# Building the count matrix of a graph in units of 128 edges and spans of 8 rows

## The chip, the cores and the metric

The kernel runs on one core of a Trainium2 chip. The metric is the device time of one execution in microseconds (us). The core has five engines that run their own instruction streams: TensorE (PE in the profile), VectorE (DVE), ScalarE (ACT), GpSimd (POOL) and SyncE (SP).
## The reference

Two rounds of a graph layer and a mixture-of-experts layer on 3125 nodes with 256 features and 50000 edges sorted by destination. What the change touches is the first graph layer, which is called twice with the same edges:

```
def gcn_conv(x, W, b, src, dst, num_nodes):
    h = x @ W
    loop = jnp.arange(num_nodes, dtype=src.dtype)
    s = jnp.concatenate([src, loop])
    d = jnp.concatenate([dst, loop])
    deg = jax.ops.segment_sum(jnp.ones_like(d, dtype=h.dtype), d, num_segments=num_nodes)
    dinv = jnp.where(deg > 0, jax.lax.rsqrt(deg), 0.0)
    norm = dinv[s] * dinv[d]
    msg = h[s] * norm[:, None]
    out = jax.ops.segment_sum(msg, d, num_segments=num_nodes)
    return out + b
```

The kernel computes the sum over edges as a product with a dense matrix of counts: entry (source, destination) is the number of edges between the two.

## The kernel before

The count matrix `adj` (BF16 numbers, 25 blocks of 128 sources by 25 blocks of 128 destination rows, here called virtual rows, as a few padding rows are put between them) is built from one-hots. The edges are cut into 196 units of UE=256 edges, two chunks of 128. The 3200 virtual rows are cut into WN=200 spans of WIN=16 rows, called windows. A step is one unit paired with one window that it reaches; there are WK=396 steps. For each chunk of a step, VectorE makes two one-hot matrices with 128 edges on the partitions: `OHS` (the source's low 7 bits, 128 columns) and `KEYS` (the source's block and the row within the window, KW=25*16=400 columns). TensorE multiplies them and adds 128x400 counts into the window's PSUM bank. Eight banks of 512 columns form a ring; a product of a zero matrix with `start=True` clears a bank ahead of its use, and ScalarE copies two finished windows at a time into `adj`.

What sets the order is written out by hand:

- VectorE, L1629 to L1637, a loop of 33 iterations with six pairs of operations in each. A pair is L1634 (four one-hots `OHS`, two steps) and L1636 (four one-hots `KEYS`). There are HOT=3 buffers; each pair waits on `step_ps` for TensorE to have read the buffer it overwrites.
- TensorE, L1129 to L1152, a loop of the same 33 iterations, with six blocks m in each. A block waits for `hot_key` (L1133/L1134) and `hot_src`, sets the PSUM addresses from registers (L1135), issues two products (L1139), a clear (L1143), two products and a clear. The bank numbers of a step come from registers, which are loaded from a table `RG` in SBUF: four loads in an iteration, of 4 (L1145, L1147) and 8 registers (L1149, L1151).
- ScalarE, L892 to L897, waits for `step_ps`, takes bank and destination from registers, and copies two windows (L896), 198 times. Its registers come 12 at a time from L889 and L890, in the last round 6 at a time.

Ahead of the loop VectorE computes the table of steps: which unit and window each step has (L1533 to L1536, TensorE's L1085 and L1087, then L1555 to L1587), the node degrees (L1593, L1594) and three-part splits of the features (L1619, L1624). Behind it TensorE multiplies `adj` with the features (L1193), which waits until the last window has been copied.

Of the kernel before, what the change touches and what calls it, by code (L numbers as in the profile page):

```python
# [5 lines left out]
ALU = mybir.AluOpType  # L6
# [69 lines left out]
WIN = 16  # L76
WN = VB * P // WIN
HOT = 3
PER = 4 * HOT
WK = -(-(UT + WN) // PER) * PER  # L80
KW = NB * WIN
ABLK = NB * P
MEMW = 53200
LINE = 4
DONE = WK // 2 + 3
CONSTS = 22
# [33 lines left out]
def build(nc, a, out):  # L120
# [3 lines left out]
    with ExitStack() as ctx:  # L124
# [44 lines left out]
        zeros = sb("zeros", [P, KW], BF16, at=place[0] - 2 * HID)  # L169
        place[0] += 2 * HID - KW // 2  # L170
# [12 lines left out]
        OHS = sb("OHS", [P, HOT, 4, P], BF16, at=spare)  # L183
# [15 lines left out]
        KEYS = sb("KEYS", [P, HOT, 4, KW], BF16, at=second)  # L199
        SLO = sb("SLO", [P, WK, 2, 2], F16)  # L200
        KEYH = sb("KEYH", [P, WK, 2, 2], F16)
        RG = sb("RG", [P, WK + 2 * LINE], I32, at=row())
# [6 lines left out]
        SF2 = sb("SF2", [P, 2, UE])  # L209
        DF2 = sb("DF2", [P, 2, UE])  # L210
        S2 = sb("S2", [P, 2, WK])
        SRCI = sb("SRCI", [P, WK, 2], I32)
        SLI = sb("SLI", [P, WK, 2], I32)
        TMPK = sb("TMPK", [P, WK, 2])
        FARK = sb("FARK", [P, WK, 2])
        WKF = sb("WKF", [P, WK])
        WI = sb("WI", [P, WK], I32)
        iotaV = sb("iotaV", [P, VB * P])
        CMPV = sb("CMPV", [P, 2, VB * P], BF16)
        CMPD = sb("CMPD", [P, 2, NPAD], BF16)  # L220
        EL2 = sb("EL2", [P, 2], I32)
# [3 lines left out]
        tlo2 = sb("tlo2", [P, 2])  # L225
        thi2 = sb("thi2", [P, 2])
# [15 lines left out]
        LT = sb("LT", [P, GB, UE])  # L242
        XL = sb("XL", [P, NB, D])
        XTL = sb("XTL", [P, 2, NPAD])
# [7 lines left out]
        KEYF = sb("KEYF", [P, WK, 2], at=keyAt)  # L252
        assert place[0] <= keyAt + 4 * UE
# [186 lines left out]
        units_ps = sem("units_ps")  # L440
        deg_ready = sem("deg_ready")
# [236 lines left out]
        def _(pool):  # L678
# [12 lines left out]
            pool.iota(DV[:, :], [[P, NB]], base=0, channel_multiplier=1, allow_small_or_imprecise_dtypes=True).then_inc(consts, 1)  # L691
            pool.iota(iotaH[:, :], [[1, KW]], base=0, channel_multiplier=0, allow_small_or_imprecise_dtypes=True).then_inc(consts, 1)
# [10 lines left out]
            pool.wait_ge(consts, 18)  # L703
# [130 lines left out]
        def _(act):  # L834
# [6 lines left out]
            act.wait_ge(consts, CONSTS)  # L841
            act.wait_ge(var_ready, 1)
# [38 lines left out]
            def window_pair(bank, to):  # L881
                return (adj[:, to:to + ABLK] if isinstance(to, int) else adj[:, bass.ds(to, ABLK)]).rearrange("p (h v) -> p h v", h=NB)[:, :, 0:2 * WIN].rearrange("p h (w v) -> p h w v", w=2),                     flat[:, bass.ds(bank, 1024)].rearrange("p (w n) -> p w n", w=2)[:, :, 0:KW].rearrange("p w (h v) -> p h w v", h=NB)

            EV = PER // 2
            regs = [act.alloc_register(f"act_w{u}") for u in range(4 * EV)]
            for i in range(WK // PER):
                if i % 2 == 0:
                    n = min(2 * EV, WK // 2 - i * EV)
                    act.load(regs[0:n], RG[64:65, i * EV:i * EV + n])  # L889
                    act.load(regs[2 * EV:2 * EV + n], RG[96:97, i * EV:i * EV + n])  # L890
                for u in range(EV):
                    bank = act.snap(regs[i % 2 * EV + u], min_val=0, max_val=6 * 512)  # L892
# [174 lines left out]

        @block.tensor
        def _(pe):
            pe.sem_inc(step_ps, 4)  # L1070
            pe.sem_inc(window_out, 2)
            pe.wait_ge(consts, CONSTS)
            pe.wait_ge(units_ready, 1)
# [55 lines left out]
            with pe.Fori(0, WK // PER) as i:  # L1129
                for m in range(2 * HOT):  # L1130
# [3 lines left out]
                    for u in range(2):  # L1134
# [6 lines left out]
                        if u == 0:  # L1141
                            pe.wait_ge(window_out, i * (2 * HOT) + (m + 1))
# [1046 lines left out]
```

## Time and profile before

| | us |
|---|---|
| median of 3 runs | 1864.05 (1864.01 to 1864.28) |
| the profiled execution | 1866.42 |
| its span | 1864.7 |
| the loop that builds the count matrix | about 92 to 341 of the span |

In the profile an engine is busy while it computes. What the sequencer does is not counted as busy and is seen only when one asks for the instructions of a line. PEclk is the clock that TensorE was granted, as a share of the full one.

### The profile page before, as it was taken

The page shows a single profiled execution, that of the slowest core. Times are in us where ns is not written, and L with a number is a line of the kernel's source. Part 1 is how long each engine was busy: PE and PEld are TensorE (multiplying, and loading weights), DVE is VectorE, ACT ScalarE, POOL GpSimd, SP SyncE. Part 2 cuts the span into 40 slices and gives each one's busy share as a digit, 9 for nine tenths or more (in the row PEclk, how much of TensorE's full clock was granted, in tenths as well). Part 3 has the DMA queues.
Part 4 walks back from the last instruction along what each step waited for, and adds up shares of the span by engine and source line. Part 5 has one row for each costly group of instructions (what it writes and reads, how often), then busy time and mean ns, then how long its engine had stood idle before and what let it go on. Part 6 is the DMA issues. An engine that isn't in the chain of part 4 may idle for free.

```text
span 1864.7 us, 26488 instructions
## 1 busy us (share of the span) xinstructions
PE 1456.1 (78%) x7421; PEld 954.8 (51%) x7422; DVE 1009.8 (54%) x2089; ACT 573.9 (31%) x1253; POOL 712.1 (38%) x773
## 2 busy tenths in 40 slices
PE   3499999999988899993256666667676977389997
PEld 2344444565655566672123333334333566389997
DVE  5899999577245743434224444444444639623332
ACT  0666666200000323331122333333233514122222
POOL 5200000122233001114756666666666416057764
PEclk8799999999999999996567777777777968589999
DMA  4000000000200200002433333333333002468885
GB/s 131 26 27 0 0 0 0 1 1 7 70 10 1 66 1 12 24 14 80 109 83 94 93 91 92 94 92 94 91 85 94 7 24 102 149 175 207 216 212 128
DMA packets 80564, 130.61 MB, mean 70 GB/s; under 512 B 16408, under 2 KB 49845, under 8 KB 80324
## 3 DMA queue, kind: packets, MB, share of 16 engines
q0 software_dynamic: 31712, 71.66, 15.5%
q10 hardware_dynamic: 15848, 29.56, 5.2%
q1 hardware_dynamic: 32892, 28.00, 4.8%
q8 instruction: 57, 0.93, 0.2%
q14 instruction: 55, 0.45, 0.1%
HBM read 110.38 MB, written 18.80 MB: 69 GB/s over the span
## 4 chain that ended last, share of the span: by engine, by line
PE 58%; DVE 12%; issue 11%; another core or an unknown queue 7%; ACT 5%; DMA 4%; POOL 2%; ACTq 1%; POOLq 1%; DVEq 0%; SPq 0%
PE ps L1349 11%; PE ps L1193 11%; PE ps L1139 9%; PE ps L1255 4%; PE ps L1269 4%; PE ps L1143 4%; PE ps L1354 3%; DMA out_dram<-mem 3%; ACT mem L985 3%; PE ps L1467 2%; PE ps L1481 2%; PE ps L1288 1%; PE ps L1394 1%; PE ps L1316 1%
## 5 line engine op out<-in xcount | busy, mean ns | idle before, releaser
L771 POOL DMA_INDIRECT mem<-table,mem x391 | 372.6, 953 | 201.2 <-issue 101.5
L1349 PE MATMUL ps<-mem 128*128 x832 | 325.0, 488 | 6.8 <-issue 1.8
L985 ACT ACTIVATE mem<-ps x416 | 162.0, 390 | 373.1 <-PE ps L1349 158.4
L1354 PE MATMUL ps<-mem 128*128 128x264 bf16 x416 | 135.3, 325 | 168.5 <-issue 93.0
L740 POOL TENSOR_SCALAR mem<-mem 128x128 f32<-128x128 f32 x100 | 71.8, 730 | 466.6 <-ACT mem L898 283.2
L1193 PE MATMUL ps<-mem 128*128 128x384 bf16 x1250 | 219.5, 332 | 7.2 <-DMA mem<-L_gnn_b_dram 3.8
L1139 PE MATMUL ps<-mem 128*128 128x400 bf16 x792 | 202.6, 337 | 28.5 <-DVE mem L1636 13.2
L1349 PEld LDWEIGHTS ps<-mem 128*128 128x128 f32 x832 | 156.0, 233 | 76.9 <-issue 59.5
L1636 DVE TENSOR_TENSOR mem<-mem 128x1600 bf16<-128x1600 f16 x198 | 194.2, 981 | 0.0
L896 ACT ACTIVATE mem<-ps x198 | 165.9, 838 | 81.4 <-PE ps L1139 74.4
L1354 PEld LDWEIGHTS ps<-mem 128*128 128x128 bf16 x416 | 45.6, 110 | 249.9 <-issue 234.8
L1193 PEld LDWEIGHTS ps<-mem 128*128 128x128 f16 x1250 | 125.2, 101 | 90.9 <-issue 4.6
L1947 DVE TENSOR_TENSOR mem<-mem,ps 128x1024 f32<-128x1024 f32 x98 | 113.0, 1215 | 101.5 <-ACT mem L1006 77.7
L1143 PE MATMUL ps<-mem 128*128 128x400 bf16 x396 | 131.9, 333 | 0.0
L1139 PEld LDWEIGHTS ps<-mem 128*128 128x128 bf16 x792 | 64.0, 97 | 123.8 <-issue 94.3
L1467 PE MATMUL ps<-mem 128*128 128x128 f32 x896 | 113.4, 281 | 4.6 <-DVE mem L2148 2.9
L1467 PEld LDWEIGHTS ps<-mem 128*128 128x128 f32 x896 | 111.3, 197 | 10.4 <-DVE mem L2148 4.1
L818 POOL DMA_INDIRECT out_dram<-mem x56 | 88.8, 1585 | 67.1 <-DMA out_dram<-mem 36.1
L761 POOL DMA_INDIRECT table_d<-mem x25 | 26.3, 1053 | 226.6 <-ACT mem L922 221.2
L1066 ACT ACTIVATE mem<-ps,mem 128x128 f32<-128x128 f32 x224 | 64.2, 368 | 147.0 <-PE ps L1467 81.3
L1481 PE MATMUL ps<-mem 128*128 x448 | 106.0, 380 | 0.0
L1255 PE MATMUL ps<-mem 128*128 128x512 f32 (+1 forms) x224 | 90.0, 551 | 5.9 <-ACT mem L944 4.3
(451 smaller groups left out, 1972.3 us busy)
## 6 DMA issues: line engine op xcount, KB each, us to landing
mem<-L_ffn_W_dram ACTq DMA_DIRECT2D x56, 512.0 KB
mem<-table,mem POOLq DMA_INDIRECT x395
mem<-x_dram SPq DMA_DIRECT2D x8, 640.0 KB, 8.8
mem<-L_ffn_W_dram SPq DMA_DIRECT2D x4, 1024.0 KB, 7.2
table<-mem SPq DMA_DIRECT2D x6, 528.0 KB
out_dram<-mem SPq DMA_DIRECT2D x6, 512.0 KB
xn_d<-mem SPq DMA_DIRECT2D x6, 512.0 KB, 3.0
mem<-L_ffn_W_dram SPq DMA_DIRECT2D x4, 512.0 KB, 5.6
```

The lines of the kernel that those rows point to most:

```text
L771: pool.indirect_dma_start(ring[:, t % RING, :], None, table3[:, :], bass.IndirectOffsetOnAxis(ap=IDX[:, t:t + 1], axis=0)).then_inc(row_in ...
L896: act.activation(*window_pair(bank, to), ACT.Copy).then_inc(window_out, 1)
L985: act.activation(Uf[:, bass.ds(to, ROW)], flat[:, bass.ds(bank, ROW)], ACT.Copy).then_inc(st_out, 1)
L1139: ins = pe.matmul(flat[:, bass.ds(bank, KW)], OHS[:, h, c, :], KEYS[:, h, c, :], start=False, stop=False, skip_group_check=True)
L1143: pe.matmul(flat[:, bass.ds(clear, KW)], zeros[:, 0:P], zeros[:, :], start=True, stop=False, skip_group_check=True)
L1193: ins = pe.matmul(ps[:, (n * VB + v) % 2, 0:3 * HID], adj[:, v * ABLK + hi * P:v * ABLK + (hi + 1) * P], HS[n][:, hi, :, :].rearrange("p t ...
L1255: ins = pe.matmul(ps[:, f % 2, 0:CH[c] * P], W1E[:, k, j, f * P:(f + 1) * P], XT[:, j, C0[c] * P:(C0[c] + CH[c]) * P], start=(j == 0), sto ...
L1349: pe.matmul(flat[:, bass.ds(bank, ROW)], OH[:, q % 2, s, :], ringW[:, bass.ds(slot, ROW)], start=False, stop=False, skip_group_check=True) ...
L1354: pe.matmul(flat[:, bass.ds(clear, ROW)], zeroG[:, 0:P], zeroG[:, :], start=True, stop=False, skip_group_check=True)
L1467: ins = pe.matmul(ps[:, 2 + j % 2, f * P:(f + 1) * P], W1T[:, j % 2, k, f * P:(f + 1) * P], XSTT[:, j % 2, k, :], start=(k == 0), stop=(k ...
L1481: ins = pe.matmul(ps[:, 4 + j % 2, 0:D], HTT[:, j % 2, c, :], W2A[c].rearrange("p e d -> p (e d)")[:, bass.ds(e * D, D)], start=(c == 0), ...
L1636: dve.tensor_tensor(KEYS[:, h, :, :].rearrange("p c (n e) -> p c n e", e=2), iotaH[:, :].rearrange("p (n e) -> p n e", e=2).unsqueeze(1).b ...
```

## The change

A unit has 128 edges (half of a DMA row of 256, HE=128), and a window has 8 virtual rows. A step is one chunk now. There are WK = 2*196 + 400 = 792 steps, KW = 25*8 = 200 columns in a one-hot `KEYS`, and two windows share a bank, 256 columns apart (SLOTW). VectorE makes the one-hots of GS=6 steps in one pair of operations, 18 steps in an iteration of the loop, so the loop has 44 iterations of three pairs. TensorE issues one product of 200 columns per step and one clear of 456 columns per two steps, in a loop of 44 iterations with three groups of six steps. The slot of each step, and for every two steps the bank to clear and the number of copies to wait for, come from registers; each group loads the registers of the next one, 6, 3 and 3 of them. ScalarE copies four windows at once, 100 times.

The table of steps is computed for 792 steps with other instructions: sources and destinations are split into low and high bits that BF16 holds exactly, a product of BF16 numbers replaces one of F32 numbers, and the tables of registers are shorter.

The core of the diff:

```diff
-WIN = 16
+HE = UE // 2
+WIN = 8
 WN = VB * P // WIN
+SLOTW = 256
+QW = 4
 HOT = 3
-PER = 4 * HOT
-WK = -(-(UT + WN) // PER) * PER
+GS = 6
+GP = GS // 2
+PER = GS * HOT
+WK = 2 * UT + WN
+WH = WK // 2
 KW = NB * WIN
+ZW = SLOTW + KW
...
+            for q in range(NQUAD):
+                if q % EV == 0:
+                    fetch_ends(q // EV + 1)
+                if q < NQUAD - 1:
+                    act.reg_alu(least, regs[q % (2 * EV)], 1, ALU.max)
+                    act.wait_ge(step_ps, act.snap(least, min_val=1, max_val=WH + HOT * GP))
...
-            pe.load(regs[0:front], RG[0:1, 0:front])
-            pe.load(regs[PER:PER + front], RG[32:33, 0:front])
+            least = pe.alloc_register("pe_least")
+            slots, clears, outs = regs[0:PER], regs[PER:PER + HOT * GP], regs[PER + HOT * GP:2 * PER]
+
+            def fetch_group(h, at):
+                where = (lambda n: slice(0, n)) if at is None else (lambda n: bass.ds(at * n, n))
+                pe.load(slots[h * GS:(h + 1) * GS], RG[0:1, where(GS)])
+                pe.load(clears[h * GP:(h + 1) * GP], RG[32:33, where(GP)])
+                pe.load(outs[h * GP:(h + 1) * GP], RG[64:65, where(GP)])
+
+            fetch_group(0, None)
             with pe.Fori(0, WK // PER) as i:
-                for m in range(2 * HOT):
-                    h = m % HOT
-                    pe.wait_ge(hot_src[h], i * 2 + (m // HOT + 1))
-                    pe.wait_ge(hot_key[h], i * 2 + (m // HOT + 1))
-                    for u in range(2):
-                        bank = pe.snap(regs[2 * m + u], min_val=0, max_val=7 * 512)
-                        clear = pe.snap(regs[PER + 2 * m + u], min_val=0, max_val=7 * 512)
-                        for j in range(2):
-                            c = 2 * u + j
-                            ins = pe.matmul(flat[:, bass.ds(bank, KW)], OHS[:, h, c, :], KEYS[:, h, c, :], start=False, stop=False, skip_group_check=True)
...
-                        pe.matmul(flat[:, bass.ds(clear, KW)], zeros[:, 0:P], zeros[:, :], start=True, stop=False, skip_group_check=True)
...
+                for h in range(HOT):
+                    pe.wait_ge(hot_src[h], i + 1)
+                    pe.wait_ge(hot_key[h], i + 1)
+                    for m in range(GP):
+                        for u in range(2):
+                            c = 2 * m + u
+                            slot = pe.snap(slots[h * GS + c], min_val=0, max_val=15 * SLOTW)
+                            ins = pe.matmul(flat[:, bass.ds(slot, KW)], OHS[:, h, c, :], KEYS[:, h, c, :], start=False, stop=False, skip_group_check=True)
                         ins.then_inc(step_ps, 1)
...
+                        clear = pe.snap(clears[h * GP + m], min_val=0, max_val=7 * 512)
+                        pe.reg_alu(least, outs[h * GP + m], 1, ALU.max)
+                        pe.wait_ge(window_out, pe.snap(least, min_val=1, max_val=DONE))
+                        pe.matmul(flat[:, bass.ds(clear, ZW)], zeros[:, 0:P], zeros[:, :], start=True, stop=False, skip_group_check=True)
+                        if m == 0:
+                            fetch_group((h + 1) % HOT, i * HOT + (h + 1))
...
+                for h in range(HOT):
+                    dve.wait_ge(step_ps, i * (HOT * GP) + GP * (h + 1))
+                    at = bass.ds(i * PER + GS * h, GS)
```

The order in which TensorE's instructions stand, first the start of an iteration before: one block of two steps and the first register load. A MATMUL row holds the weight load too. ISA is a bundle of register operations that the sequencer carries out, REGISTER_ALU a single one, TENSOR_LOAD a load of registers from SBUF; waits are not printed.

```order
L1135 ISA
L1139 MATMUL ps<-mem 128x400 x2
L1142 ISA
L1143 ISA
L1143 MATMUL ps<-mem 128x400
L1135 ISA
L1139 MATMUL ps<-mem 128x400 x2
L1143 ISA
L1143 MATMUL ps<-mem 128x400
L1145 ISA
L1145 TENSOR_LOAD mem
```

The same place on TensorE now: the first two steps of a group of six and the loads behind them.

```order
L1185 ISA
L1186 MATMUL ps<-mem 128x200
L1185 ISA
L1186 MATMUL ps<-mem 128x200
L1188 ISA
L1191 ISA
L1191 MATMUL ps<-mem 128x456
L1173 ISA
L1173 TENSOR_LOAD mem
L1174 ISA
L1174 TENSOR_LOAD mem
L1175 ISA
L1175 TENSOR_LOAD mem
```

Each product has a bundle of its own now, each clear has two, and every group of six steps has three loads with three bundles, where an iteration of twelve steps of twice the edges had four.

On VectorE the loop that makes the one-hots stood like this before, one pair:

```order
L1634 ISA
L1634 TENSOR_TENSOR mem<-mem 128x512
L1636 ISA
L1636 TENSOR_TENSOR mem<-mem 128x1600
```

And now, one pair of the same loop:

```order
L1679 ISA
L1679 TENSOR_TENSOR mem<-mem 128x768
L1681 ISA
L1681 TENSOR_TENSOR mem<-mem 128x1200
```

The pair has 1968 elements in place of 2112, and there are 132 pairs in place of 198.

## Rows read from the trace of the kernel before

**Rows 1.** Busy time by stretch: length, then each engine's busy time (instructions), clock, DMA.
```profile
93.00:98.60 5.60, 5.00 (x16) 2.27 (x17) 5.04 (x9) 2.51 (x3) 0.00 (x0) 0.50 0.00 0
102.00:340.00 238.00, 222.69 (x1152) 98.26 (x1150) 237.29 (x389) 160.84 (x193) 0.00 (x0) 1.00 0.02 5
```

**Rows 2.** The one-hots' two lines: duration min/median/max in ns, first and last start.
```profile
L1634 DVE TENSOR_TENSOR mem<-mem x198: 406/415/427, 92.0 to 337.6; 128x512 bf16<-128x512 f16 x198
...
L1636 DVE TENSOR_TENSOR mem<-mem x198: 973/981/987, 92.4 to 337.9; 128x1600 bf16<-128x1600 f16 x198
```

**Rows 3.** PE sequencer's instructions in the loop, by line, same columns.
```profile
L1129 PEldq FUSED_REGOPS  x33: 50/50/50, 80.8 to 333.0; - x33
L1129 PEldq ALU_OP  x33: 32/32/32, 101.3 to 340.1; - x33
L1129 PEldq COMPARE_BRANCH  x33: 76/208/242, 101.4 to 340.2; - x33
...
L1133 PEldq EVENT_SEMAPHORE  x198: 51/51/51, 93.4 to 339.4; - x198
...
L1135 PEldq FUSED_REGOPS  x396: 56/56/56, 93.5 to 339.9; - x198
...
L1142 PEldq ALU_OP  x165: 32/32/42, 94.9 to 339.7; - x165
...
L1143 PEldq FUSED_REGOPS  x396: 37/37/37, 93.7 to 340.0; - x198
```

**Rows 4.** PE's register loads and their address bundles: 4 registers (L1145), 8 (L1149).
```profile
L1145 PEldq FUSED_REGOPS  x33: 65/65/65, 94.2 to 333.9; - x33
L1145 PEldq TENSOR_LOAD <-mem x33: 331/335/862, 94.3 to 334.0; - x33
...
L1149 PEldq FUSED_REGOPS  x33: 51/51/51, 97.8 to 337.2; - x33
L1149 PEldq TENSOR_LOAD <-mem x33: 587/592/595, 97.9 to 337.3; - x33
```

**Rows 5.** A load of 8 and the waits at L1133, 286 to 288 us.
```profile
L1151 PEldq TENSOR_LOAD <-mem x1: 594/594/594, 286.8 to 286.8; - x1
...
L1133 PEldq EVENT_SEMAPHORE  x2: 51/51/51, 286.0 to 287.4; - x2
```

**Rows 6.** ACT's register loads: 12 (L889), 6 (L889's last), 8 (L1053), 8 (L973).
```profile
L889 ACTq TENSOR_LOAD <-mem x17: 759/782/985, 92.1 to 331.9; - x17
...
L889 ACTq TENSOR_LOAD <-mem x1: 759/759/759, 331.9 to 331.9; - x1
...
L1053 ACTq TENSOR_LOAD <-mem x7: 537/547/719, 1627.0 to 1817.5; - x7
...
L973 ACTq TENSOR_LOAD <-mem x104: 712/722/735, 914.5 to 1498.7; - x104
```

**Rows 7.** Order of time, 285 to 288 us and the loop's end: start, length, instruction.
```profile
285.93 0.98 DVE L1636 TENSOR_TENSOR mem<-mem 128x1600 bf16<-128x1600 f16 x1
...
286.69 0.50 PE L1139 MATMUL ps<-mem 128*128 128x400 bf16 x2
...
287.04 0.33 PE L1143 MATMUL ps<-mem 128*128 128x400 bf16 x1
...
341.59 1.67 PE L1193 MATMUL ps<-mem 128*128 128x384 bf16 x9 [0.76 <-ACT mem L898]
```

**Rows 8.** ACT's copies of two windows, by line.
```profile
L896 ACT ACTIVATE mem<-ps x198: 837/837/841, 94.2 to 339.3; - x198
```

**Rows 9.** Table of steps ahead of the loop: DVE's instructions in order of time.
```profile
23.30 1.17 DVE L1536 SCALAR_TENSOR_TENSOR mem<-mem 128x396 f32<-128x396 f32 x2
...
38.02 0.18 DVE L1552 TENSOR_SCALAR mem<-mem 128x25 f32<-128x25 f32 x1 [2.70 <-remote]
...
43.97 0.57 DVE L1563 TENSOR_SCALAR mem<-mem 128x792 f32<-128x792 f32 x1
...
62.46 1.49 DVE L1593 TENSOR_TENSOR mem<-mem 128x1280 f32<-128x1280 int32 x1
```

More of the change, by code:

```diff
@@ L182, in build @@
         ZT = sb("ZT", [P, HID])
-        OHS = sb("OHS", [P, HOT, 4, P], BF16, at=spare)
+        place[0] = spare
+        RG = sb("RG", [P, WK + 2 * LINE], I32, at=row())
         assert place[0] <= spare + 6 * P + HID
@@ L198, in build @@
         assert place[0] <= second
[L199 to L202, printed above, removed]
+        KEYS = sb("KEYS", [P, HOT, GS, KW], BF16, at=second)
+        OHS = sb("OHS", [P, HOT, GS, P], BF16)
+        SLO = sb("SLO", [P, WK, 2], F16)
+        KEYH = sb("KEYH", [P, WK, 2], F16)
         iotaH = sb("iotaH", [P, KW], F16)
@@ L841, in _ @@
             act.wait_ge(consts, CONSTS)
+            for n in range(4):
+                act.wait_ge(bits_ready, n // 2 + 1)
+                act.activation(BITB[:, n, :, :], BITS[:, n, :, :], ACT.Copy).then_inc(bits_taken, 1)
             act.wait_ge(var_ready, 1)
@@ L879, in _ @@
             act.wait_ge(deg_ready, 3)
[L881 to L885, printed above, removed]
@@ L897, in _, with fetch_ends @@
-            act.wait_ge(step_ps, WK + 5)
-            act.activation(*window_pair(6 * 512, (VB - 1) * ABLK + P - 2 * WIN), ACT.Copy).then_inc(window_out, 1)
+            EV = 2 * CHK
+            regs = [act.alloc_register(f"act_w{u}") for u in range(2 * EV)]
+            least = act.alloc_register("act_least")
+            NQUAD = WN // QW
+            def fetch_ends(i):
+                n = min(EV, NQUAD - i * EV)
+                if n > 0:
+                    act.load(regs[i % 2 * EV:i % 2 * EV + n], RG[96:97, i * EV:i * EV + n])
@@ new lines, in _ @@
+            ch.mark(dve.tensor_scalar(RG[ends, ask], RG[ends, ask], 1, None, ALU.arith_shift_right))
+            ch.mark(dve.tensor_scalar(RG[0:1, 0:WK], WI[0:1, :], 15, 8, ALU.bitwise_and, ALU.logical_shift_left))
+            odd = WKF[:, :].rearrange("p (m s) -> p m s", s=2)[:, :, 1]
+            for r, m in ((slice(32, 33), 2.0), (slice(64, 65), 6.0)):
+                ch.mark(dve.tensor_scalar(SRX[r, :], odd[r, :], m, None, ALU.add))
+            dve.wait_ge(dve_op, ch.value())
+            ch.mark(dve.tensor_scalar(RG[32:33, 0:WH], SRX[32:33, :], 14, 8, ALU.bitwise_and, ALU.logical_shift_left))
```

214 lines of the change are left out of this document (109 added, 105 removed).

## The prediction, made before the changed kernel ran

> **What bounds the kernel now.** I read the busy time by stretch first, since the change sits in one stage. From 102 to 340 us VectorE is busy for 237.29 of 238 us, TensorE for 222.69, ScalarE for 160.84 [rows 1]. So the loop that builds the count matrix looks bound by VectorE's one-hots. The view of its two lines says the same: 198 pairs, the first at 92.0, the last at 337.6, which is 245.6/197 = 1.247 us a pair, against 0.415 + 0.981 = 1.396 us of recorded time, of which some 0.15 overlaps [rows 2]. The loop lasts about 246 us, and nothing else is worth reading before it is settled what sets the new one.
>
> The busy rows don't show what TensorE's sequencer does, so I asked for the lines of its loop one by one [rows 3, 4]. An iteration (12 steps) takes (340.1 - 101.3)/32 = 7.46 us. In it stand 48 sequencer instructions: 6 waits of 0.051, 12 bundles of 0.056 (L1135), 12 of 0.037 (L1143), 6 of about 0.032 (L1142), loop control of 0.050 + 0.032 + 0.208, four register loads, two of 0.335 and two of 0.592, their address bundles of 0.065 and three times 0.051, and one more of 0.032. That is 0.306 + 0.672 + 0.444 + 0.192 + 0.290 + 1.854 + 0.218 + 0.032 = 4.01 us of recorded duration. The rest, 3.45 us, is 0.072 us behind each instruction, the dispatch of 36 products among it. Is this time waiting for the one-hots, or is it work? A load tells: it begins at 286.8 and lasts 0.594, so it ends at 287.4, and the wait at L1133 is recorded at 287.4 [rows 5], though the one-hots it waits for were done at 285.93 + 0.98 = 286.91 [rows 7]. So the sequencer came late, held up by its own load. It stands in line: wait, arithmetic, load and dispatch follow each other. Before, TensorE's sequencer needs nearly as much as VectorE; it is a second bound just under the first.
>
> **The change part by part.**
>
> VectorE. Per pair 6*128 = 768 and 6*200 = 1200 elements. The two lines differ by 1088 elements and 0.566 us, 0.52 ns an element, with 0.149 us fixed [rows 2]. So 0.548 + 0.773 - 0.15 = 1.17 us a pair, times 132 = 155 us, 91 us less than now. VectorE alone would allow a loop of 155 us.
>
> TensorE's array. Two products of 400 columns start 0.35 us before the clear behind them [rows 7], 0.175 each. By columns a product of 200 is 0.088 and a clear of 456 is 0.20: a group of six steps is 6*0.088 + 3*0.20 = 1.13 us, 149 us for 132 groups. It would fit beside VectorE.
>
> ScalarE. 100 copies of as many elements as each of the 198 now, 0.837 us [rows 8], 84 us in place of 166, off the path.
>
> TensorE's sequencer. This is the term that decides. The order shows for a group of six steps: one wait, six bundles L1185 (one for each product), three L1188, three L1191, three loads with a bundle each, and one third of the loop's control, three instructions. That is 20 instructions for six half-size steps. Durations: the wait 0.051; L1185 and L1188 lie between L1143 and L1135 in size, I take 0.046, nine times = 0.414; L1191 is like L1143, 3*0.037 = 0.111; address bundles 0.08 + 0.065 + 0.051 = 0.196; a third of 0.290 = 0.09 [rows 3, 4]. Sum 0.86. Behind each instruction I take 0.067, a little under 0.072, since nine products to 20 instructions are fewer than 36 to 48: 1.34. So 2.20 us before a single register is loaded, already above the 1.86 us a group (246/132) at which the loop would be as long as now.
>
> The loads. A group loads 6, 3 and 3 registers. TensorE's rows have only 4 (0.335) and 8 (0.592) [rows 4], 0.257 for four more, with 0.078 fixed. The counts that are no multiple of four have one near row, on ScalarE: 12 registers take 0.782, but the last load of L889, of 6, takes 0.759, and 8 take 0.547 at L1053 [rows 6]. From 8 to 12 is 0.235 for four; 6 should be 0.43 if time went by count. It is 0.759 = 0.077 + 0.235 + 2*0.223: four are as cheap as one, and each left over costs nearly as much as four. I take that, at 0.24 for one left over on TensorE: 6 registers 0.078 + 0.257 + 0.48 = 0.815, and 3 registers 0.078 + 0.72 = 0.80. Together 2.41 us. The weak place is L973, where 8 take 0.722 on ScalarE [rows 6]; so something besides the count matters there, and TensorE shows no odd count at all. The bounds: by count alone 6 take 0.46 and 3 take 0.27, 1.01 us together; with the 6 as above and 3 priced as four, 0.815 + 2*0.335 = 1.49; and if loads of 6 that begin off a multiple of four go one by one (every second one, 0.078 + 6*0.24 = 1.52), 1.17 + 1.60 = 2.77.
>
> A group is then 2.20 + 2.41 = 4.61 us, 132 groups 609 us, and the loop is 609 - 246 = 363 us longer. VectorE and ScalarE, which need 1.17 and 0.64 us a group, wait. The array is busy 1.13 us in 4.61; should its clock fall to the lower level, where a stretch has 0.50 [rows 1], the work is 2.26 us and still fits. What stands behind is the product L1193, which starts at 341.59 [rows 7] on a warm array; started at half clock it loses about 2.5 us, as the stretch from 93 to 98.6 took 5.6 us to get warm [rows 1]. I add 2.5.
>
> On register loads the Trainium skill, DMA: Bandwidth & Descriptors, section Latency and other measured facts, gives a floor of about 600 ns for a `tensor_load`. The trace doesn't hold to it for four registers, 0.335 [rows 4]. By that floor the three loads would be 1.80 us, a group 4.00 and the loop 528 us, which gives 2149 us.
>
> The table of steps. On VectorE the two operations of L1536 take 1.17 us [rows 9]; with the two of L1533 and two casts before them I put it at some 3 us. They give way to eight operations of 792 elements (0.57 recorded, some 0.5 apart at L1563 [rows 9]; half of that if 2-byte numbers go twice as fast), four masks, four short comparisons and a subtraction of 3168 numbers (1.7 by the 0.52 ns above): 7 to 8.5 us, so 4 to 5.5 more. Behind L1552 the table took from 38.02 to 62.46, 24.4 us [rows 9]; fourteen one-row operations in chains become eight, mostly unchained, and I take 5 us off. TensorE's 44 BF16 products of 396 columns (0.175 warm, twice that cold, 8 to 15 us) lie under the 13 us of statistics. Net nothing, 5 us either way.
>
> Sum, from the span: 1864.7 + 363 + 2.5 = 2230; the median of the runs lies 0.65 us under the span. Forecast **2230 us**, 19.6% slower. With a left-over register at 0.22 to 0.26 and 0.060 to 0.072 behind an instruction the group is 4.3 to 4.85, its own range 2190 to 2265.
>
> **The rivals.**
>
> *Three registers cost what four cost* (a group 2.20 + 1.49 = 3.69, loop 487): 2106 us. For it: nothing forbids a single access for three; against it: the 0.759 of L889's last load.
>
> *Loads go by count* (a group 3.21, loop 424): 2043 us. For it TensorE's own two points; against it the same row of ScalarE.
>
> *Each load costs what eight registers cost*, 0.592, whatever its count [rows 4]: 1.78 us, a group 3.98, the loop 525 us, 2146 us. Against it: the 0.335 of L1145. The floor of the skill's page named above is this rival.
>
> *Loads that begin off a multiple of four are dearer* (a group 2.20 + 2.77 = 4.97, loop 656): 2277 us. The tables are read at every third and every sixth entry now, which before always began on a multiple of four; no row shows such a load.
>
> *The sequencer hides behind the engines* (the other side). If arithmetic and loads of registers ran beside the dispatch of products that are already decoded, the loop would be bound by VectorE, 155 us, and 1864 - 91 = 1773 us would come out. It decides once the sequencer needs under 1.17 us for a group, and the kernel is faster than now from 1.86 us down. For it: in busy time TensorE and VectorE look like the only bounds, and both sink. Against it: the load and the wait behind it [rows 5, 7], and that the 20 instructions alone are 0.86 us of recorded duration and the loads at least 1.01. The Trainium skill has a rule that would speak for this rival: Advanced Engine Details and Errata, section Sequencer Loop, says that other engine instructions can be read and queued while a control instruction executes. In rows 5 the next instruction did not begin before the load ended.
>
> **How the numbers follow.** The forecast 0.57. Three as four 0.12, the floor 0.08, by count 0.08, dearer off a multiple 0.06, the sequencer hidden 0.06, something that leaves the time within the step of what can be told 0.01, other slower ends 0.02. The range from 2095 to 2275 holds the forecast, three as four and the floor, 0.77, and most of the way to the dearer loads, 0.80; by count and the faster case are left out. A difference of 0.2% is about what a measurement of this kernel can tell. Faster: 0.06; within 0.2%: 0.01; slower: 0.93.
>
> **What would show it.** In the profile after, VectorE and ScalarE should be idle for most of the loop, VectorE 155 us busy in some 610, waiting for TensorE, and TensorE's idle time should be put down to "issue". The loads at L1173 should last 0.8 us and those at L1174 and L1175 0.8 too; these three lines settle between the rivals: 0.46 and 0.27 is by count, 0.335 three as four. L1185 should be recorded at 0.045 to 0.05. The loop, read from the first to the last row of L1178, should have 13.8 us an iteration of 18 steps. The table of steps should begin and end within 5 us of now. The prediction is wrong in its main step if the loop is shorter than 246 us, or if the one-hots leave no idle time.

## The result and the profile after

The changed kernel takes **2359.38 us** (median of 8 runs, 2357.14 to 2363.59) against 1865.63 us for the kernel before in the same session: a ratio of 1.264, 95% interval 1.263 to 1.266. The forecast was 2230 us, with a range up to 2275. The direction and the bound were right, the size was not. The profiled execution's span is 2361.6 us, 496.9 more than before.

I read the same views in the same order. Busy time by stretch first, after the changed kernel (length; PE, PEld, DVE, ACT, POOL busy; clock; DMA):

```profile
108.00:835.00 727.00, 326.49 (x1184) 141.52 (x1184) 166.23 (x284) 83.08 (x99) 0.00 (x0) 0.50 0.01 2
837.00:845.00 8.00, 8.00 (x43) 4.47 (x42) 0.56 (x1) 0.00 (x0) 1.86 (x4) 0.85 0.00 0
```

Against [rows 1] no engine is busy even half of the loop, and the granted clock, 1.00 in the loop before, is 0.50 here, the lower of its two levels, with TensorE busy for 326 of 727 us. The page's groups and the waits' lines say what everyone waits for:

```profile
L1186 PE MATMUL ps<-mem 128*128 128x200 bf16 x792 | 209.1, 368 | 414.2 <-issue 400.4
...
L1679 DVE TENSOR_TENSOR mem<-mem 128x768 bf16<-128x768 f16 x132 | 73.7, 558 | 549.7 <-PE ps L1186 549.7
...
L932 ACT ACTIVATE mem<-ps 128x800 f16<-128x800 f32 x100 | 83.9, 839 | 645.6 <-PE ps L1186 645.6
```

VectorE and ScalarE wait for TensorE, and TensorE waits for "issue", its own sequencer. Its instructions by line (duration min/median/max in ns, first and last start):

```profile
L1173 PEldq TENSOR_LOAD <-mem x133: 993/1021/1651, 93.1 to 830.8; - x133
...
L1174 PEldq TENSOR_LOAD <-mem x133: 767/774/793, 94.2 to 832.0; - x133
...
L1175 PEldq TENSOR_LOAD <-mem x133: 937/941/2732, 95.1 to 833.0; - x133
...
L1178 PEldq ALU_OP  x44: 36/36/42, 123.7 to 835.1; - x44
...
L1185 PEldq FUSED_REGOPS  x792: 44/50/56, 107.3 to 834.7; - x198
...
L1188 PEldq FUSED_REGOPS  x396: 93/93/109, 107.6 to 834.8; - x198
...
L1191 PEldq FUSED_REGOPS  x396: 42/48/48, 107.8 to 835.0; - x198
```

L1178 gives the pace: (835.1 - 123.7)/43 = 16.54 us an iteration, **5.51 us a group**, where 4.61 were forecast. The median of L1173 hides two kinds of loads. Here are two neighbouring loads of six, asked for one by one:

```profile
L1173 PEldq TENSOR_LOAD <-mem x1: 1002/1002/1002, 401.8 to 401.8; - x1
...
L1173 PEldq TENSOR_LOAD <-mem x1: 1634/1634/1634, 407.2 to 407.2; - x1
```

The first begins at entry 324 of its table (a multiple of four), the second at 330. They alternate so all through the loop, 1.32 us on the mean. TensorE's tables also grew, which the text ahead of the prediction has the other way round: it loads 12 words for each of 132 groups now, 1584, where it loaded 24 in each of 33 iterations, 792; only ScalarE's became shorter.

The stages in time order: VectorE's first one-hot starts at 106.0 in place of 92.0 [rows 2], 13.9 later; from there to the first product L1235 it is 730.4 us in place of 249.6, 480.9 more; the rest is 2.1 longer. Sum 496.9, the whole difference. What stands out ahead of the loop is VectorE's idle time, the two long pieces here of the chain that ended last (start, length, what):

```profile
41.69 3.38 another core or an unknown queue
...
45.09 0.18 DVE mem L1602
45.27 16.87 another core or an unknown queue
...
62.17 0.40 DVE mem L1605 x2
```

VectorE stands still for 16.87 us ahead of L1605, where the table of steps goes on, and stood 1.20 us ahead of L1555, the same instruction, in the trace of the kernel before. The product it needs ended at 50.5 us (L1131), 11.7 us before it went on. The pieces of the 13.9 are: 1.4 from a later start of the whole, 5.3 more of VectorE's work ahead of the statistics, 0.4 in the statistics, 15.7 more of this wait, and 8.9 less from there to the degrees; the rest up to the loop is as long as before (0.1 more).

### The profile page after: what moved, and what is told of

Its sections match the earlier page's. It is cut to its first block, busy times and chain, and to the rows that moved or that the text cites. A ratio compares the mean times of both kernels' runs of the same rounds, so it can differ in the third digit from the quotient of the medians.

```text
span 2361.6 us, 26690 instructions
## 1 busy us (share of the span) xinstructions
PE 1550.0 (66%) x7447; PEld 993.5 (42%) x7448; DVE 933.2 (40%) x1969; ACT 493.1 (21%) x1158; POOL 711.8 (30%) x777
## 4 chain that ended last, share of the span: by engine, by line
PE 52%; issue 25%; DVE 9%; another core or an unknown queue 6%; ACT 4%; DMA 2%; ACTq 1%; POOL 1%; POOLq 0%; SPq 0%; DVEq 0%
PE ps L1391 9%; PE ps L1235 8%; PE ps L1191 7%; PE ps L1186 7%; PE ps L1297 3%; PE ps L1311 3%; PE ps L1509 3%; PE ps L1523 2%; PE ps L1396 2%; ACT mem L1021 2%; PE ps L1330 1%; DMA out_dram<-mem 1%; PE ps L1436 1%; PE ps L1358 1%
## 5 line engine op out<-in xcount | busy, mean ns | idle before, releaser
L1186 PE MATMUL ps<-mem 128*128 128x200 bf16 x792 | 209.1, 368 | 414.2 <-issue 400.4
L1186 PEld LDWEIGHTS ps<-mem 128*128 128x128 bf16 x792 | 92.8, 117 | 561.7 <-issue 528.3
L1679 DVE TENSOR_TENSOR mem<-mem 128x768 bf16<-128x768 f16 x132 | 73.7, 558 | 549.7 <-PE ps L1186 549.7
L1021 ACT ACTIVATE mem<-ps x416 | 162.0, 389 | 368.8 <-PE ps L1391 165.2
L1191 PE MATMUL ps<-mem 128*128 128x456 bf16 x396 | 227.5, 575 | 0.0
L1235 PE MATMUL ps<-mem 128*128 128x384 bf16 x1250 | 220.9, 334 | 6.0 <-DMA mem<-L_gnn_b_dram 3.9
L932 ACT ACTIVATE mem<-ps 128x800 f16<-128x800 f32 x100 | 83.9, 839 | 645.6 <-PE ps L1186 645.6
L1235 PEld LDWEIGHTS ps<-mem 128*128 128x128 f16 x1250 | 125.6, 101 | 90.5 <-issue 5.8
L1396 PEld LDWEIGHTS ps<-mem 128*128 128x128 bf16 x416 | 45.3, 109 | 248.3 <-issue 233.6
L844 POOL DMA_INDIRECT out_dram<-mem x56 | 88.7, 1584 | 68.0 <-DMA out_dram<-mem 30.8
L1681 DVE TENSOR_TENSOR mem<-mem 128x1200 bf16<-128x1200 f16 x132 | 102.4, 776 | 0.0
```

Source lines behind the costliest of these rows:

```text
L1021: act.activation(Uf[:, bass.ds(to, ROW)], flat[:, bass.ds(bank, ROW)], ACT.Copy).then_inc(st_out, 1)
L1186: ins = pe.matmul(flat[:, bass.ds(slot, KW)], OHS[:, h, c, :], KEYS[:, h, c, :], start=False, stop=False, skip_group_check=True)
L1191: pe.matmul(flat[:, bass.ds(clear, ZW)], zeros[:, 0:P], zeros[:, :], start=True, stop=False, skip_group_check=True)
L1235: ins = pe.matmul(ps[:, (n * VB + v) % 2, 0:3 * HID], adj[:, v * ABLK + hi * P:v * ABLK + (hi + 1) * P], HS[n][:, hi, :, :].rearrange("p t ...
L1396: pe.matmul(flat[:, bass.ds(clear, ROW)], zeroG[:, 0:P], zeroG[:, :], start=True, stop=False, skip_group_check=True)
L1681: dve.tensor_tensor(KEYS[:, h, :, :].rearrange("p c (n e) -> p c n e", e=2), iotaH[:, :].rearrange("p (n e) -> p n e", e=2).unsqueeze(1).b ...
```

## The experiments

The experiments are named e1 to e10. Six of them (e1, e2, e3, e5, e7, e8) were executed once, so they are read from the rows of their traces. The kernel before took 1873 to 1882 us (medians) in the sessions of the experiments, up to 0.9% more than in the first. The changed kernel shows no such drift, as far as one run tells: e2, whose loop has the same pace, took 2361.81 us beside 1872.93, where the changed kernel took 2359.38 beside 1865.63. So a comparison with the kernel before is given as a ratio within a session, and the difference between two variants of the changed kernel is read from their traces.

**What a load of registers costs.** There were two tries. The first (e1) added loads ahead of the loop in the kernel before:

```diff
+            pe.load(regs[0:1], RG[0:1, 0:1])
+            pe.load(regs[0:2], RG[0:1, 0:2])
...
+            pe.load(regs[0:6], RG[96:97, 0:6])
             pe.load(regs[0:front], RG[0:1, 0:front])
```

> The kernel before, with 26 extra register loads of TensorE ahead of the loop (their values are overwritten by the loads that follow): 1, 2, 3, 4, 5, 6, 8 and 12 words at the start of a row, then 3, 4 and 6 words from places 1, 2 and 3 of that row, then 3, 4 and 6 words from the rows of partitions 32, 64 and 96. It prices the term on which the forecast failed. Theory of the prediction (price by count alone, each left-over word nearly as dear as four): 3 words 0.80 us, 4 words 0.335, 5 words 0.57, 6 words 0.81, 8 words 0.59, 12 words 0.85, at every place and in every row. Rival A, now the likelier (words come four at a time only from a place that is a multiple of four; all others come one by one): 6 words at the row's start about 1.0, 6 words from place 2 about 1.64, and 4 words from place 1, 2 or 3 about 1.1, three times the 0.335 of the aligned four; 3 words about 0.77 anywhere, 0.94 in the row of partition 64. Rival B (the loads were dear in the changed loop because the array and VectorE work at the same time): here, ahead of the loop, 6 words from place 2 take 0.8 like 6 words from the start. The loop itself starts some 15 to 20 us later than in the kernel before, if PE's setup is what the loop waits for, or not at all later if VectorE's is; its length stays 246 us.

It told nothing of loads: the words were overwritten unused, the added loads were not in the built program, and only the two old ones ran. The time was 1869.55 us beside 1872.93, the kernel before again. The second (e5) used each load's last word:

```diff
+            pe.load(regs[0:6], RG[0:1, 2:8])
+            pe.reg_alu(seen, seen, regs[5], ALU.bitwise_or)
...
+            pe.reg_alu(seen, seen, 28, ALU.logical_shift_right)
+            zero = pe.snap(seen, min_val=0, max_val=8)
+            pe.matmul(flat[:, bass.ds(zero, KW)], zeros[:, 0:P], zeros[:, :], start=True, ...)
```

> The kernel before, with 22 extra register loads of TensorE ahead of the loop whose last word is used each time (an OR into a register that goes into the place of one more clearing product, where its top bits make 0), so that none falls away. Price by place (theory now held: four words come at once from a place that is a multiple of four, every other word alone at 0.23 to 0.26 us): row 0 from its start: 1 word 0.30, 2 words 0.55, 3 words 0.77, 4 words 0.335, 5 words 0.65, 6 words 1.0, 7 words 1.2, 8 words 0.60, 12 words 0.85. 6 words from place 2: 1.64; from place 4: 1.0, as from place 0; from place 1: 1.64 or so. 4 words from place 1: 1.1. 8 words from place 2: 2.1. 3 words from place 2 or 3: 0.77. Row of partition 64: 3 words 0.94. By the prediction's theory (count alone): 0.80 for 3, 0.335 for 4, 0.81 for 6 from every place, 0.59 for 8 from every place. By the theory that the loop's contention makes them dear: 6 words from place 2 take 0.8 here, where VectorE and the array do not run the loop. The loop starts 15 to 25 us later or not at all later; its length stays 246 us.

The sequencer's rows of that kernel, in the order of the program. L1131 to L1145: 2, 3, 4, 5, 6, 7, 8, 12 words from entry 0 of row 0; L1147: 6 words from entry 2; L1149: 6 from 4; L1151: 4 from 1; L1153: 8 from 2; L1161, L1163: 3 words from partition 64, twice; L1165: 3 from partition 32; L1169: 8 from partition 64, behind a load from 96 (L1167, 6 words, 1.014 us).

```profile
L1131 PEldq TENSOR_LOAD <-mem x1: 546/546/546, 92.9 to 92.9; - x1
L1133 PEldq TENSOR_LOAD <-mem x1: 767/767/767, 93.6 to 93.6; - x1
L1135 PEldq TENSOR_LOAD <-mem x1: 340/340/340, 94.5 to 94.5; - x1
L1137 PEldq TENSOR_LOAD <-mem x1: 607/607/607, 95.0 to 95.0; - x1
L1139 PEldq TENSOR_LOAD <-mem x1: 831/831/831, 95.8 to 95.8; - x1
...
L1143 PEldq TENSOR_LOAD <-mem x1: 593/593/593, 98.0 to 98.0; - x1
L1145 PEldq TENSOR_LOAD <-mem x1: 854/854/854, 98.7 to 98.7; - x1
L1147 PEldq TENSOR_LOAD <-mem x1: 1477/1477/1477, 99.8 to 99.8; - x1
L1149 PEldq TENSOR_LOAD <-mem x1: 822/822/822, 101.4 to 101.4; - x1
L1151 PEldq TENSOR_LOAD <-mem x1: 1011/1011/1011, 102.4 to 102.4; - x1
L1153 PEldq TENSOR_LOAD <-mem x1: 1940/1940/1940, 103.5 to 103.5; - x1
...
L1161 PEldq TENSOR_LOAD <-mem x1: 961/961/961, 109.1 to 109.1; - x1
L1163 PEldq TENSOR_LOAD <-mem x1: 768/768/768, 110.2 to 110.2; - x1
L1165 PEldq TENSOR_LOAD <-mem x1: 962/962/962, 111.2 to 111.2; - x1
...
L1169 PEldq TENSOR_LOAD <-mem x1: 606/606/606, 113.4 to 113.4; - x1
```

Two rules fit. First, a load that begins at an entry that is a multiple of four gets each full four words for about the price of one, and each word left over costs 0.22 to 0.27. A load that begins elsewhere pays every word alone, about 0.23 each, even where it runs over four aligned ones: the eight words from entry 2 hold the entries 4 to 7 and take 1.940, the eight from entry 0 take 0.593. The prediction's formula for odd counts holds where the load begins well: 0.831 for six (0.815 forecast), 0.767 for three (0.80, and three cost as much from entries 2 and 3). Of my new numbers the six at entry 0 was too dear (1.0 expected) and the misplaced ones somewhat (1.64, 2.1). Contention within the loop is out as the cause: nothing of the loop runs here, and the six from entry 2 still take 1.477. The expectation for the loop's own length failed too (some 10 us more): the added loads were late, and VectorE, which had begun, waited 11.3 us for PE inside the loop.

Second, some loads cost 0.17 to 0.19 more: L1161 but not L1163, L1165 but not L1169. All of them follow a load from the other pair of partitions, 0 and 32 on one side, 64 and 96 on the other. I read these as the two halves (0 to 63, 64 to 127); TensorE's loads show only these four partitions, so where the border lies is not shown. The rule was made from these rows, so it needed a run of its own. In e8 the count words were moved from partition 64 to 32:

```diff
-                pe.load(outs[h * GP:(h + 1) * GP], RG[64:65, where(GP)])
+                pe.load(outs[h * GP:(h + 1) * GP], RG[32:33, where(GP, WH + LINE)])
```

> The changed kernel with its count words (L1175) moved from the row of partition 64 to the free end of the row of partition 32. Counts, places within four and instructions stay as they are. All loads seen so far fit one rule: a load costs 0.17 to 0.19 us more when the load before it on the engine read from the other half of the partitions (0 to 63 against 64 to 127): 0.961 then 0.768 for three words from partition 64 after partition 0 and again; no extra between 0 and 32, or between 96 and 64. By this theory L1173 falls from 1.00 and 1.64 us to 0.83 and 1.47, L1175 from 0.94 to 0.77, L1174 stays at 0.77: 0.34 us a group, 45 us in all, about 2315 us. Rival (partition 64 itself is dear, or the first touch of a new place): L1175 falls or not, and L1173 stays at 1.00 and 1.64, at most 22 us: 2337 us or more.

```profile
L1173 PEldq TENSOR_LOAD <-mem x133: 824/1017/1476, 92.8 to 784.0; - x133
...
L1174 PEldq TENSOR_LOAD <-mem x133: 762/768/792, 93.8 to 785.0; - x133
...
L1175 PEldq TENSOR_LOAD <-mem x133: 762/767/2292, 94.7 to 786.0; - x133
...
L1178 PEldq ALU_OP  x44: 36/36/42, 122.3 to 787.9; - x44
```

The best case of L1173 falls by 0.169, its worst by 0.175, L1175's median by 0.174, and L1174 stays. An iteration takes (787.9 - 122.3)/43 = 15.48 us, 0.354 less a group; the time is 2321.27 us and the span 42 us shorter. The rule of the halves holds, and the rival, that partition 64 itself is dear, is out, since L1173 reads from partition 0.

**Is it the sequencer?** In e2 each product is issued twice (so the counts are doubled):

```diff
-                            ins = pe.matmul(flat[:, bass.ds(slot, KW)], OHS[:, h, c, :], ...)
+                            for _ in range(2):
+                                ins = pe.matmul(flat[:, bass.ds(slot, KW)], OHS[:, h, c, :], ...)
```

> The changed kernel with each 200-column product issued twice, so each count is doubled and the output differs. It tells whether the loop is set by TensorE's sequencer or by the array. Sequencer theory: a product between two register bundles costs the sequencer 0.014 to 0.03 us, six more in a group, so the loop grows by 0.1 to 0.2 us a group, 11 to 25 us in all: 2370 to 2385 us. If the array set the pace (six products at the half clock, 0.167 us each, more in each group): 1.0 us a group, 132 us: about 2490 us. The idle time of PE, put down to issue, should shrink by what the array works more.

```profile
108.00:835.00 727.00, 398.79 (x1977) 246.23 (x1978) 165.05 (x282) 83.95 (x100) 0.48 (x1) 0.62 0.01 2
```

The time is 2361.81 us, and an iteration by L1178 still takes 16.53 us; 792 products more cost nothing, not even the 11 us that I gave them. So the array is out. The second product of a pair has the address of the first and no bundle of its own. In e7 there is one more operation on registers for a pair of steps:

```diff
-                        clear = pe.snap(clears[h * GP + m], min_val=0, max_val=7 * 512)
+                        pe.reg_alu(spare, clears[h * GP + m], 0xE00, ALU.bitwise_and)
+                        clear = pe.snap(spare, min_val=0, max_val=7 * 512)
```

> The changed kernel with one more register operation per pair of steps: the clear word is masked with 0xE00 before its use, which changes no value. On the sequencer it is one instruction more, three a group, 396 in all. It tests that the sequencer sets the pace, and what an instruction costs beyond its recorded duration. Sequencer theory: its own 0.033 us and a gap of 0.07 us, 0.10 us x 396 = +41 us: about 2400 us. If a gap belongs only to bundles, or operations merge: +13 us, 2372 us. If anything else set the pace (VectorE's one-hots, the array): 0.

```profile
L1178 PEldq ALU_OP  x44: 36/36/36, 124.6 to 873.7; - x44
...
L1188 PEldq ALU_OP  x396: 32/32/42, 107.6 to 873.3; - x198
```

An iteration takes (873.7 - 124.6)/43 = 17.42 us, 0.88 more for nine operations: 0.098 each, its recorded 0.032 and 0.066 behind it. The time is 2399.96 us. The two runs together show it: what PE computes is free here, what its sequencer executes is the loop.

**What the misplaced loads are worth.** In e4 the same words come in loads of 12, all from multiples of four, out of partitions 0 and 32:

```diff
+                    if g % 2 == 0:
+                        pe.load(slots, RG[0:1, at])
+                        pe.load(others, RG[32:33, at])
...
-                        if m == 0:
-                            fetch_group((h + 1) % HOT, i * HOT + (h + 1))
```

> The changed kernel with the same words loaded in two loads of 12 for every two groups (slots in one row; clear and count words side by side in another), each from a place that is a multiple of four, instead of six loads of 6, 3 and 3 words. Products, waits and register bundles are as they were. If the words' count sets the price (twelve words a group as now), the loop keeps 3.0 us of loads a group and only the four fewer loads' gaps and bundles go, about 0.5 us a group: about 2290 us. If the four-at-a-time rule holds: two loads of 0.85 us with bundles and gaps are 2.1 us for two groups in place of 7.25 us, a gain of 5.1 us by 66 pairs = 339 us and some 10 us of loop control (22 iterations in place of 44): 2000 to 2020 us, and the loop is still set by the sequencer at about 2.9 us a group, slower than the kernel before. If the loads are dear only for contention in the loop: loads of 12 take well over 0.85 us.

```profile
L1174 PEldq TENSOR_LOAD <-mem x66: 845/848/1040, 92.3 to 476.1; - x66
...
L1175 PEldq TENSOR_LOAD <-mem x66: 846/847/1646, 93.5 to 477.1; - x66
...
L1176 PEldq ALU_OP  x22: 36/36/42, 113.6 to 474.1; - x22
```

2009.4 us (2006.22 to 2012.41), inside the range given. A group is (474.1 - 113.6)/21/6 = 2.86 us. The span is 351 us shorter, of the 497 that the change had added. Most of it is the way the tables are read; a part is that the loop has 22 iterations in place of 44 (control of 0.29 us of rows and three gaps of 0.07, about 11 us by that estimate). With it mended the kernel is still 7.2% slower than before (interval of the ratio 1.068 to 1.077).

**The 14 us ahead of the loop.** In e3 POOL's 25 row gathers were held back:

```diff
             pool.wait_ge(units_ready, 2)
+            pool.wait_ge(units_ps, 2)
             for b in range(NB):
                 pool.indirect_dma_start(ROWS...
```

> The changed kernel, in which POOL starts the 25 row gathers only when PE has finished the products of the step tables (POOL waits for units_ps = 2 ahead of them). It tests why the loop began 14 us later than before: VectorE's L1605 waited 16.9 us and started at 62.17 us, though PE's products end at about 50.5 us. If the gathers' traffic holds up PE or VectorE: L1605 starts at 50 to 53 us, the table part ends some 11 us earlier, and the loop starts about 95 us where the gathers' results are not what is waited for, else at their end plus the count and scaling steps (100 to 115 us). If they do not: L1605 still starts at about 62 us and the loop starts later than at 106 us by what the gathers are late.

```profile
L1606 DVE TENSOR_SCALAR mem<-ps,mem x2: 235/240/244, 40.9 to 41.1; 128x25 f32<-128x25 f32 x2
...
L738 POOL DMA_INDIRECT mem<-units,mem x25: 946/948/1604, 41.8 to 75.9; - x25
```

L1606, the L1605 of the changed kernel, starts at 40.9 in place of 62.2, and the time is 2351.79 us. It starts even sooner than I expected, since PE's own products ran without gaps and ended at 40.9 in place of 50.5. Then the count waits for the last gather, and the loop starts at 96.7, 9 us earlier than in the changed kernel. So the order matters: in the three traces with the gathers held (e3, e6, e9) VectorE waits 0.3 to 1.6 us here, in the six of the changed table with early gathers (after, e2, e4, e7, e8, e10) 16.3 to 17.2.

But gathers in flight do not hold up the engines by themselves. In e3 the same gathers run from 41.8 to 76.8 us, and in the window from 42 to 58.5 VectorE is busy for 15.6 of 16.5 us beside them. And the wait is no mark of the changed table. In e5, whose program is the kernel before's to the letter up to the added loads at 91.8 us, TensorE's products end at 34.3 and VectorE waits all the same; so it does in e1, which is in effect the kernel before itself:

```profile
32.76 1.50 PE L1087 MATMUL ps<-mem 128*128 128x396 f32 x4
...
60.47 0.39 DVE L1602 TENSOR_SCALAR mem<-ps,mem 128x25 f32<-128x25 f32 x2 [22.96 <-remote]
...
50.92 0.40 DVE L1581 TENSOR_SCALAR mem<-ps,mem 128x25 f32<-128x25 f32 x2 [13.77 <-issue]
```

The first two rows are of e5, the last of e1. Three traces with the table of before thus have 1.2, 13.8 and 23.0 us at this place, and loops that start at 92.0, 94.6 and 104.6; those with the changed table and early gathers start at 104.5 to 106.0. How much of the 14 us is the change's is therefore not shown, nor what VectorE waits for (the transfers, their descriptors, the fetching of instructions). It stays open, as does whether this wait is what moved the kernel before's time between the sessions.

**A version that beats both.** From all this I stripped the loop for the sequencer in e6: 24 slot words and 4 count words a load; one wait for the copies a group in place of three; no clearing products, ScalarE zeroes the four spans behind its copy; one wait for the one-hots; 12 groups an iteration; the gathers held.

```diff
+                    if c == 0:
+                        pe.load(slots, RG[0:1, bass.ds((i * HOT + g // 4) * (4 * GS), 4 * GS)])
+                        pe.load(outs, RG[64:65, bass.ds((i * HOT + g // 4) * 4, 4)])
...
+                    copied = act.activation(flat[:, bank:bank + QW * SLOTW]..., zeros[:, 0:KW]..., ACT.Copy)
```

> The changed kernel with its loop stripped for the sequencer: (1) words loaded 24 (slots of four groups) and 4 (count words, one a group) at a time from places that are multiples of four; (2) one wait for the copies a group, at its head, in place of three; (3) no clearing products in the loop: ScalarE zeroes the four spans behind its copy, and PE zeroes all 16 slots once ahead of the loop; (4) the second one-hot's wait alone, which comes after the first's; (5) 12 groups in an iteration; (6) the row gathers held until PE's step-table products are done. Sequencer theory, from the pitches in the changed kernel's trace: six products with their bundles 6 x 0.128 = 0.77; the wait 0.11; the count word's bundles 0.2; loads (1.62 + 0.335 + 0.39 for bundles and gaps)/4 = 0.59; control 0.04: 1.70 us a group, 132 groups = 225 us, against 728 us in the changed kernel and 246 us in the kernel before; VectorE alone would need 155 us. With a loop start about 3 us later than in the kernel before: 1864 - 21 + 3 = about 1846 us, 1835 to 1860, a ratio of 0.99 to the kernel before. Rival: ScalarE becomes the bound (a copy 0.84 and a zeroing 0.84 with a wait between them, about 1.9 us for each of 96 groups of four spans = 182 us spread evenly, but more where spans come close together): the loop takes 240 to 260 us and the time is 1860 to 1885 us. Rival: the loads of 24 are dearer than 1.62 us.

```profile
L1183 PEldq TENSOR_LOAD <-mem x33: 1782/1792/4702, 83.0 to 308.1; - x33
...
L1184 PEldq TENSOR_LOAD <-mem x33: 503/507/515, 85.0 to 310.1; - x33
...
L1185 PEldq ALU_OP  x33: 32/32/42, 100.1 to 311.6; - x33
```

And from the waits of its loop (us in total, times, longest):

```profile
PE ps L1190 <- ACT ps L940: 60.8, 24, 3.2
```

The time is 1843.48 us, a ratio of 0.980 (0.978 to 0.982). Four groups take (311.6 - 100.1)/32 = 6.61 us, 1.65 a group (1.70 expected). The rival is seen in the wait for the zeroing, 60.8 us in all, but it does not set the loop as a whole. Both loads pay the 0.17 of the other half, which leads to the next, e9, with the count words in partition 32.

> The lean kernel (loads of 24 and 4, one wait a group, no clearing products, zeroing by ScalarE, row gathers held) with its count words in the row of partition 32 in place of 64. By the theory of the two halves the load of 24 falls from 1.79 to 1.62 us and the load of 4 from 0.507 to 0.335, 0.34 us for four groups, 33 times: 11 us off the sequencer's loop. PE also waited 60 us for ScalarE's zeroing, in places where spans come close together; there the gain is lost. About 1836 us, 1832 to 1843; a ratio of 0.976 to 0.979 to the kernel before. Rival: ScalarE's chain sets the loop as a whole: 1843 us, no gain.

```profile
L1183 PEldq TENSOR_LOAD <-mem x33: 1614/1618/3957, 84.3 to 297.7; - x33
...
L1184 PEldq TENSOR_LOAD <-mem x33: 328/333/696, 86.4 to 299.5; - x33
...
L1185 PEldq ALU_OP  x33: 32/32/42, 101.4 to 300.8; - x33
```

The time is **1833.34 us**, 0.974 of the kernel before (0.973 to 0.976), the fastest here. Its slowest execution, 1837.14 us, is also 1.4% under the fastest of the kernel before in any session, 1864.01. Both loads fall as expected. Last came e10, the same with the gathers early again:

> The kernel of e9_lean_half with the 25 row gathers issued as early as in the changed kernel, not held until PE's step-table products are done. If holding them is what brought the loop's start forward (96 us against 106 in the changed kernel), VectorE's wait for PE before the step table comes back, the loop starts at 104 to 107 us and the time is 9 to 12 us above that of e9_lean_half: about 1847 us. If the hold does nothing in this kernel: the same as e9_lean_half.

The time is 1841.34 us (0.978, 0.976 to 0.981). VectorE's wait is back: the cast of the step table (L1607 in the changed kernel) starts at 62.4 in place of 42.2, the loop at 104.5 in place of 96.9. The hold is worth 8 us, a little under what I gave it; the other part of the gain is the loop's. The hold was not tried in the kernel before.

## Why the prediction missed, step by step

- **What bounds it.** Right. The argument from a load and the wait behind it [rows 5, 7] that the sequencer works in line was the one that mattered; e2 and e7 show the same from two sides. The rival in which it hides behind the engines (1773 us) is out. The Trainium skill's rule in Advanced Engine Details and Errata, section Sequencer Loop, that other engine instructions can be queued while a control instruction executes, would have made that time as the prediction read it; here e7's operation was paid in full.
- **VectorE, array, ScalarE.** Right: one-hots of 0.559 and 0.776 us, 166 us busy in the stretch; the array idle for more than half of it, at the lower clock; ScalarE 84 us.
- **The loads: the step that failed.** The prediction had 0.815 us for 6 registers and 0.80 for 3, together 2.41 us a group. Measured: (1.00 + 1.64)/2 + 0.774 + 0.941 = 3.03. The count was priced well (e5). Two prices were missing: half of the loads of six begin off a multiple of four, +0.32 a group on the mean; and two of three loads change to the other half of the partitions, +0.34 (the prices of the aligned loads were 0.05 too high). The first was named as a rival with 0.06 and even its bound, 2.77, was below. The second had no row on TensorE: its loads before go from partition 0 to 32 and back [rows 4]. ScalarE's rows, 0.722 at L973 against 0.547 for as many words [rows 6], had the same 0.175 in them. The prediction called that "the weak place" and took nothing for it; L973 reads from partitions 34 and 96 in turn, L1053 always from partition 0. The Trainium skill's floor of 600 ns (DMA: Bandwidth & Descriptors, section Latency and other measured facts) was a rival at 2149 us; L1135 of e5, 0.340, is again below it.
- **Bundles.** L1188 was taken at 0.046 like a small one and takes 0.093, +0.14 a group; L1185 and L1191 are +0.02 and +0.03. All durations but the loads: 1.06 against 0.86. Behind an instruction it was 0.071, not 0.067: +0.08.
- Together these are 0.90 us a group, 119 us in 132 groups. From the first one-hot to the first product behind the loop 480.9 us were added where 363 were forecast, so this stage makes 118 of the 131 us by which the profiled execution (2361.6) missed the sum (2230.2); the next point is the other 14. The large terms all missed to the same side, so no luck hid a part of the miss.
- **The table of steps.** Forecast 0, 5 either way; measured +13.9, the other large miss. VectorE's work ahead of the statistics grew by 5.3, as forecast (4 to 5.5). The step that failed is to let VectorE wait for nothing but TensorE's products, which were to lie under the 13 us of statistics. In the changed kernel they ended 5.2 us after the wait began (in e3 only 0.7 after), and VectorE stood for another 11.7. The prediction took this wait from one trace, 1.2 us; e1 and e5 have 13.8 and 23.0 with the table of before. The 8.9 us gained behind the wait are no shorter table either: in e1 and e5 VectorE needs 43.7 and 44.1 us from the wait to the loop, in the changed kernel 43.8, and only the trace of before has 52.6, with gaps. A row of before that could warn is L1552's wait for "remote" [rows 9]; I took its 2.70 us as given. What the wait is for stays open.
- **The cold start** of the next stage: 2.5 us forecast, nothing left of it in the end. The granted clock is 0.50 up to 838 us, 0.64 up to 840 and 1.00 behind, but the 1250 products of L1235 start from 836.4 to 1101.4, those of L1193 before from 341.6 to 606.7, 265 us both. The 2.1 us by which the rest is longer lie behind them, and no run explains them.
- The sums of two rivals, 2106 and 2043 us, leave out the 2.5 us of the cold start, which the other sums have.

## What to carry to other kernels

Where a loop takes registers from memory, price each load by count, by place and by what was loaded before it: on this chip four aligned words cost 0.34 us, three words 0.77, and eight words 0.59 or 1.94 according to where they begin. Lay such tables out in whole fours, in one half of the partitions, and load many words at once, in loads that begin on a multiple of four. Before halving the work of an operation, count what the sequencer does for each: smaller steps divide the engines' time but not the sequencer's.

## What the runs showed of the hardware that was not expected

- A load of registers that begins off a multiple of four pays each word alone, also those that stand aligned: eight words 1.940 us from entry 2, 0.593 from entry 0 (e5).
- A load of registers from the other half of the partitions than the engine's load before it costs 0.17 to 0.19 us more. Seen on TensorE between partitions 0 and 32 and partitions 64 and 96, in the changed kernel, e5, e6, e8 and e9; on ScalarE the rows of L973 fit it.
- A second product to the same address, with no bundle between, costs the sequencer nothing (e2), while one operation on registers costs 0.098 us (e7).
- With the indirect gathers issued early an instruction of VectorE that needs none of their data started 21 us later than with them held (62.2 against 40.9, e3), though VectorE ran beside the same gathers for 15.6 of 16.5 us a little later in e3. The wait also stands in two of three traces with the table of before (e1, e5).
- Of the building and not of the chip: the loads of registers whose words no one reads were not in the built program (e1). To time one, its words must be used.
